# Capsule routing on eight cores: three row gathers under way, remainders on GpSimd, the table behind the rows, smaller parameters

### What is the reference?

```python
def reference(seq, emb_table, s_w, s_b):          # N_ITEMS 12500, HIDDEN 128, SEQ 200, K 4, ITERS 3, BATCH 512
    mask = (seq != 0)
    u = emb_table[seq] @ s_w + s_b                 # -> (b, K, s, HIDDEN)
    capsule_b = zeros((b, K, s))
    for _ in range(ITERS):
        capsule_b = where(mask == 0, -10000.0, capsule_b)
        c = softmax(capsule_b, axis=1)
        v = squash(einsum('bks,bksd->bkd', c, u))
        capsule_b = capsule_b + einsum('bksd,bkd->bks', u, v)
    w = softmax(einsum('bd,bkd->bk', emb_table[seq[:, -1]], v), axis=-1)
    final = einsum('bk,bkd->bd', w, v)
    return final @ emb_table.T
```

### Which lines change?

Three gathers are under way instead of two. GpSimd makes the first remainder of a tile itself, one tile at a time, between two gathers, and VectorE's `split_rest` stages go. All table pieces are issued behind the rows. The parameters shrink from 898 KB to about 330 KB: the transposed weights are made on TensorE and copied by ScalarE, the bias is spread over the partitions by a matmul with a row of ones, and the bias and the table's row 0 come as one row. The stages are listed anew.

```diff
 TABLE_PIECES = 20
-EARLY_PIECES = 4
-ROWS_UNDER_WAY = 2
-PARAMS = {"w": K * D, "wT": K * D, "bias_all": K * D, "bias_rows": D, "bias_col": K, "row0": D}
+EARLY_PIECES = 0
+ROWS_UNDER_WAY = 3
+PARAMS = {"w": K * D, "bias_rows": D, "bias_col": K}
+ROW_PARAMS = {"bias": K * D, "row0": D}
...
 ORDER_TEXT = """
...
-share_bias:1.2
-sum:1.2 final:0.2 capsules:1.2 final_copy:0.2 score:0.0 square:1.2 one_plus:1.2 log:1.2 match:1.2 score:0.1 length:1.2
-score_copy:0.0 denominator:1.2 inverse:1.2 score:0.2 factor:1.2 score_copy:0.1 attend:1.2 match_sum:1.2 score_copy:0.2
...
+add_parts:1.1 masked_sum:1.1 final:0.2 scale:1.1 accumulate:1.1 final_copy:0.2 score:0.0 peak:1.1 shift:1.1 exp:1.1
+score:0.1 score_copy:0.0 total:1.1 invert:1.1 score:0.2 coefs:1.1 score_copy:0.1 coef_low:1.1 routes:1.1 shares:1.1
+score_copy:0.2 share_bias:1.2 sum:1.2 capsules:1.2 score:0.3 square:1.2 match:1.2 log:1.2 score:0.4 one_plus:1.2
...
 # SyncE
-            sp.wait_ge(weights_landed, 16)
+            sp.wait_ge(weights_landed, 32)
             for i in range(TABLE_PIECES):
                 if i == EARLY_PIECES:
                     wait_rows(sp, GROUPS * TILES)
...
 # GpSimd
-            for n in range(GROUPS * TILES):
+            for n in range(GROUPS * TILES + ROWS_UNDER_WAY):
                 g, t = divmod(n, TILES)
-                if n >= ROWS_UNDER_WAY:
-                    before = n - ROWS_UNDER_WAY
+                before = n - ROWS_UNDER_WAY
+                if before >= 0:
                     pool.wait_ge(rows_landed[before % (ROWS_UNDER_WAY + 1)], 16 * (before // (ROWS_UNDER_WAY + 1) + 1))
-                nc.gpsimd.indirect_dma_start(
-                    out=exact[:, n, 0, :], out_offset=None, in_=table,
-                    in_offset=bass.IndirectOffsetOnAxis(ap=index[:, g, t:t + 1], axis=0)
-                ).then_inc(rows_landed[n % (ROWS_UNDER_WAY + 1)], 16)
+                if n < GROUPS * TILES:
+                    nc.gpsimd.indirect_dma_start(
+                        out=exact[:, n, 0, :], out_offset=None, in_=table,
+                        in_offset=bass.IndirectOffsetOnAxis(ap=index[:, g, t:t + 1], axis=0)
+                    ).then_inc(rows_landed[n % (ROWS_UNDER_WAY + 1)], 16)
+                if before >= 0:
+                    nc.gpsimd.tensor_tensor(exact[:, before, 1, :], exact[:, before, 0, :], high_half(exact[:, before, 0, :]),
+                                            ALU.subtract).then_inc(rest_ready, 1)
...
 # ScalarE
             act.dma_start(params[:, :], params_in).then_inc(weights_landed, 16)
+            act.dma_start(row_params[:, :], row_params_in).then_inc(weights_landed, 16)
...
-            nc.scalar.activation(bias_gram[:, :, 0:D], bias_all.rearrange("p (k e) -> p k e", k=K), ACT.Copy, scale=down
+            act.wait_ge(w_turned, 1)
+            nc.scalar.copy(wT[:, :], logits_ps[0][:, :]).then_inc(w_turn_copied, 1)
+            act.wait_ge(bias_spread_over, 1)
+            nc.scalar.activation(bias_gram[:, :, 0:D], logits_ps[1][:, :].rearrange("p (k e) -> p k e", k=K), ACT.Copy, scale=down
...
 # VectorE
-                if stage == "split_rest":
-                    b, here = g * BLOCKS + i, tiles_of(g, i)
-                    wait_rows(dve, tiles_to(g, i))
-                    nc.vector.tensor_tensor(exact[:, here, 1, :], exact[:, here, 0, :], high_half(exact[:, here, 0, :]), ALU.subtract
-                                            ).then_inc(rest_ready, 1)
-                elif stage == "split_low":
-                    b, here = g * BLOCKS + i, tiles_of(g, i)
-                    dve.wait_ge(rest_ready, b + 1)
+                if stage == "split_low":
+                    here = tiles_of(g, i)
+                    dve.wait_ge(rest_ready, tiles_to(g, i))
...
 # TensorE
-            pe.wait_ge(weights_landed, 16)
+            pe.wait_ge(weights_landed, 32)
+            for k in range(K):
+                here = slice(k * D, (k + 1) * D)
+                last = nc.tensor.transpose(logits_ps[0][:, here], w[:, here], ident)
+            last.then_inc(w_turned, 1)
+            pe.wait_ge(ones_ready, 1)
+            mm(logits_ps[1][:, :], ones_row[:, :], bias_row, True, True).then_inc(bias_spread_over, 1)
+            pe.wait_ge(w_turn_copied, 1)
             for k in range(K):
                 here = slice(k * D, (k + 1) * D)
                 last = mm(logits_ps[0][:, here], wT[:, here], wT[:, here], True, True)
             last.then_inc(gram_ready, 1)
+            pe.wait_ge(grams_copied, 2)
```

More of the change, by code:

```diff
@@ L101 @@
 ORDER_TEXT = """
[L102 to L121, removed]
@@ L122 @@
-log:0.2 shift:1.1 length:0.2 one_plus:0.2 exp:1.1 denominator:0.2 inverse:0.2 total:1.1 factor:0.2 attend:0.2
-invert:1.1 match_sum:0.2 coefs:1.1 least:0.2 coef_low:1.1 attention:0.2 routes:1.1 shares:1.1 gain:0.2 share_bias:1.2
-sum:1.2 final:0.2 capsules:1.2 final_copy:0.2 score:0.0 square:1.2 one_plus:1.2 log:1.2 match:1.2 score:0.1 length:1.2
-score_copy:0.0 denominator:1.2 inverse:1.2 score:0.2 factor:1.2 score_copy:0.1 attend:1.2 match_sum:1.2 score_copy:0.2
-score:0.3 least:1.2 attention:1.2 score:0.4 score_copy:0.3 gain:1.2 score:0.5 score_copy:0.4 final:1.2 score_copy:0.5
@@ L127 @@
-score:0.6 final_copy:1.2 score:1.0 score_copy:0.6 score:1.1 score_copy:1.0 score:1.2 score_copy:1.1 score:1.3
-score_copy:1.2 score:1.4 score_copy:1.3 score:1.5 score_copy:1.4 score:1.6 score_copy:1.5 score_copy:1.6
+newest:0.0 masked_first:0.0 newest_copy:0.0 share_bias:0.0 split_low:0.0 turn:0.0 turn_copy_even:0.0 first:0.0
+turn_copy_odd:0.0 masked_first:1.0 share_bias:1.0 split_low:0.1 turn:0.1 turn_copy_even:0.1 first:0.1
+turn_copy_odd:0.1 split_low:0.2 turn:0.2 turn_copy_even:0.2 first:0.2 turn_copy_odd:0.2 split_low:0.3 first:0.3
@@ new lines @@
+turn:0.3 turn_copy_even:0.3 first:0.4 sum:0.0 capsules:0.0 split_low:0.4 turn:0.4 high:0.0 turn_copy_odd:0.4 mid:0.0
+low:0.0 spread_bias:0.0 square:0.0 turn_back:0.0 log:0.0 one_plus:0.0 back_copy:0.0 length:0.0 project:0.0
+denominator:0.0 inverse:0.0 factor:0.0 spread_factor:0.0 add_parts:0.0 masked_sum:0.0 split_low:1.0 scale:0.0 turn:1.0
+peak:0.0 shift:0.0 turn_copy_even:1.0 first:1.0 exp:0.0 turn_copy_odd:1.0 total:0.0 invert:0.0 coefs:0.0 coef_low:0.0
+routes:0.0 shares:0.0 share_bias:0.1 sum:0.1 split_low:1.1 capsules:0.1 turn:1.1 high:0.1 mid:0.1 turn_copy_even:1.1
@@ new lines @@
+first:1.1 turn_copy_odd:1.1 square:0.1 spread_bias:0.1 low:0.1 log:0.1 one_plus:0.1 turn_back:0.1 length:0.1
+denominator:0.1 back_copy:0.1 inverse:0.1 factor:0.1 project:0.1 spread_factor:0.1 masked_sum:0.1 split_low:1.2
+add_parts:0.1 turn:1.2 scale:0.1 turn_copy_even:1.2 first:1.2 turn_copy_odd:1.2 accumulate:0.1 split_low:1.3 peak:0.1
+first:1.3 shift:0.1 turn:1.3 exp:0.1 total:0.1 turn_copy_even:1.3 invert:0.1 first:1.4 coefs:0.1 sum:1.0 capsules:1.0
+split_low:1.4 coef_low:0.1 turn:1.4 high:1.0 shares:0.1 mid:1.0 routes:0.1 low:1.0 square:1.0 turn_copy_odd:1.4
@@ new lines @@
+turn_back:1.0 log:1.0 one_plus:1.0 sum:0.2 spread_bias:1.0 back_copy:1.0 length:1.0 project:1.0 denominator:1.0
+inverse:1.0 factor:1.0 spread_factor:1.0 add_parts:1.0 masked_sum:1.0 share_bias:0.2 scale:1.0 capsules:0.2 peak:1.0
+shift:1.0 exp:1.0 square:0.2 total:1.0 invert:1.0 log:0.2 coefs:1.0 length:0.2 coef_low:1.0 match:0.2 routes:1.0
+shares:1.0 one_plus:0.2 denominator:0.2 inverse:0.2 factor:0.2 attend:0.2 share_bias:1.1 sum:1.1 capsules:1.1
+match_sum:0.2 high:1.1 mid:1.1 low:1.1 square:1.1 least:0.2 turn_back:1.1 spread_bias:1.1 log:1.1 one_plus:1.1
@@ new lines @@
+back_copy:1.1 length:1.1 project:1.1 attention:0.2 denominator:1.1 inverse:1.1 factor:1.1 gain:0.2 spread_factor:1.1
+add_parts:1.1 masked_sum:1.1 final:0.2 scale:1.1 accumulate:1.1 final_copy:0.2 score:0.0 peak:1.1 shift:1.1 exp:1.1
+score:0.1 score_copy:0.0 total:1.1 invert:1.1 score:0.2 coefs:1.1 score_copy:0.1 coef_low:1.1 routes:1.1 shares:1.1
+score_copy:0.2 share_bias:1.2 sum:1.2 capsules:1.2 score:0.3 square:1.2 match:1.2 log:1.2 score:0.4 one_plus:1.2
+length:1.2 score_copy:0.3 denominator:1.2 inverse:1.2 factor:1.2 score:0.5 score_copy:0.4 attend:1.2 match_sum:1.2
@@ L129 @@
+score_copy:0.5 score:0.6 least:1.2 attention:1.2 score_copy:0.6 gain:1.2 final:1.2 final_copy:1.2 score:1.0 score:1.1
+score_copy:1.0 score:1.2 score_copy:1.1 score:1.3 score_copy:1.2 score:1.4 score_copy:1.3 score:1.5 score_copy:1.4
+score:1.6 score_copy:1.5 score_copy:1.6
 """
@@ L135, in schedule, with capsule_routing @@
     return [(stage, int(g), int(j)) for stage, g, j in entries]
-def capsule_routing(nc, seq_in, table, tableT, params_in, consts_in, out):
+def capsule_routing(nc, seq_in, table, tableT, params_in, row_params_in, consts_in, out):
     USERS, SEQ = seq_in.shape
@@ L143, in capsule_routing @@
     PARAM, PARAM_COLS = columns(PARAMS)
+    ROW_PARAM, ROW_PARAM_COLS = columns(ROW_PARAMS)
     CONST, CONST_COLS = columns(constant_columns(USERS))
@@ L171, in capsule_routing @@
         consts = sb("consts", [P, CONST_COLS])
```

(26 more changed lines are left out.)

### Where does the old version spend its time?

How to read it: one execution, slowest core, us unless ns; L and a number is a source line. 1 busy time by engine, 2 the same in 40 slices (tenths; PEclk the granted TensorE clock), 3 DMA queues, 4 the chain that set the end, 5 groups by cost and what they waited for, 6 DMA issues and landing times.

```text
span 126.4 us, 2559 instructions; the slowest of 8 cores (123.7 to 126.4 us)
## 1 busy us (share of the span) xinstructions
PE 71.5 (57%) x860; PEld 47.1 (37%) x860; DVE 48.1 (38%) x181; ACT 27.1 (21%) x85; POOL 32.0 (25%) x37
## 2 busy tenths in 40 slices
PE   0003910079704557860535798998893599999400
PEld 0003810066504334750532474886581552222000
DVE  1475400231304425606623166587646622303100
ACT  4121320011100204010110124302413333652200
POOL 0032421555555655554556200000000000000000
PEclk9999995555555555555555555555555555999975
DMA  0194782111111111211110158999960001369990
GB/s 14 26 262 118 168 194 106 42 42 38 35 36 42 36 27 40 47 42 44 42 40 27 42 135 151 239 274 295 314 231 0 8 0 73 145 219 224 188 176 11
DMA packets 6418, 13.24 MB, mean 105 GB/s; under 512 B 1264, under 2 KB 3056, under 8 KB 6400
## 3 DMA queue, kind: packets, MB, share of 16 engines
q1 hardware_dynamic: 5056, 9.65, 29.1%
q0 software_dynamic: 1056, 2.13, 6.8%
q10 hardware_dynamic: 288, 1.23, 3.8%
HBM read 9.81 MB, written 3.20 MB: 103 GB/s over the span
## 4 chain that ended last, share of the span: by engine, by line
PE 30%; issue 20%; DMA 17%; DVE 15%; POOL 5%; another core or an unknown queue 3%; ACT 2%; DVEq 1%; SPq 0%; POOLq 0%; ACTq 0%
DMA exact<-in_table,index 15%; PE turned L906 10%; PE sums_bank L906 7%; PE capsules_bank L906 6%; POOL exact L475 5%; PE logits_ps L906 4%; PE turned L966 3%; DMA seq<-in_seq 2%; DVE exact L700 1%; DVE step_logits L761 1%; DVE top L658 1%; DVE keys L660 1%; DVE outst L818 1%; DVE exact L706 1%
## 5 line engine op out<-in xcount | busy, mean ns | idle before, releaser
L475 POOL DMA_INDIRECT exact<-in_table,index x32 | 30.8, 961 | 32.3 <-DMA exact<-in_table,index 16.9
L966 PE MATMUL turned<-ident,exact 128*128 128x128 bf16 x96 | 12.1, 308 | 15.6 <-DVE exact L706 15.3
L966 PEld LDWEIGHTS turned<-ident,exact 128*128 128x128 bf16 x96 | 9.3, 139 | 20.4 <-issue 20.3
L700 DVE TENSOR_TENSOR exact<-exact 128x512 f32<-128x512 f32 (+1 forms) x10 | 5.8, 584 | 23.5 <-DMA exact<-in_table,index 23.5
L906 PE MATMUL turned<-tableT_sb,final 128*32 128x448 f32 (+1 forms) x112 | 14.2, 630 | 0.5 <-issue 0.2
L534 ACT COPY partsT<-turned 128x384 f32<-128x384 f32 x8 | 3.8, 479 | 38.6 <-PE turned L966 38.6
L906 PE MATMUL sums_bank<-even_coef,exact 128*128 128x2 bf16 (+1 forms) x92 | 5.4, 183 | 8.2 <-DVE exact L706 6.6
L906 PE MATMUL sums_bank<-coef_parts,exact 128*128 128x16 f16 x192 | 6.4, 174 | 5.3 <-issue 3.3
L906 PEld LDWEIGHTS sums_bank<-even_coef,exact 128*128 128x128 bf16 (+1 forms) x92 | 5.2, 127 | 9.0 <-issue 9.0
L906 PEld LDWEIGHTS sums_bank<-coef_parts,exact 128*128 128x128 bf16 x192 | 5.8, 104 | 6.8 <-issue 6.7
L714 DVE COPY partsT<-turned 128x384 f32<-128x384 f32 x8 | 4.4, 554 | 8.4 <-PE turned L966 4.6
(11 more groups left out here) (114 smaller groups left out, 92.3 us busy)
## 6 DMA issues: line engine op xcount, KB each, us to landing
tableT_sb<-in_tableT SPq DMA_DIRECT2D x20, 312.5 KB, 8.0
scores<-outst SPq DMA_DIRECT2D x12, 224.0 KB, 4.1
params<-in_params ACTq DMA_DIRECT2D x1, 898.0 KB, 6.9
exact<-in_table,index POOLq DMA_INDIRECT x32
scores<-outst SPq DMA_DIRECT2D x2, 218.5 KB, 4.7
consts<-in_consts ACTq DMA_DIRECT2D x1, 306.0 KB, 2.9
seq<-in_seq SPq DMA_DIRECT2D x2, 25.0 KB, 2.6
newest<-in_table,newest_index POOLq DMA_INDIRECT x1, 5.5
```

The lines of the kernel that those rows point to most:

```text
L475: nc.gpsimd.indirect_dma_start(out=exact[:, n, 0, :], out_offset=None, in_=table, in_offset=bass.IndirectOffsetOnAxis(ap=index[:, g, t:t + ...
L700: nc.vector.tensor_tensor(exact[:, here, 1, :], exact[:, here, 0, :], high_half(exact[:, here, 0, :]), ALU.subtract).then_inc(rest_ready, 1)
L966: last = nc.tensor.transpose(dst[:, j * P:(j + 1) * P], part(g * TILES + pair * PAIR + j // X_PARTS, j % X_PARTS), ident16[:, :])
```

### What were the times without the change?

| | |
|---|---|
| time, median of 3 runs (lowest to highest) | 127.66 us (127.39 to 127.89) |
| profiled execution, its own time | 128.04 us |
| its span on the slowest core (core 3) | 126.4 us |
| spans of the eight cores | 123.7 to 126.4 us |
| busy: TensorE, VectorE, ScalarE, GpSimd | 71.5, 48.1, 27.1, 32.0 us |
| mean granted TensorE clock, cores 0 to 7 | 0.676, 0.981, 0.646, 0.630, 0.655, 0.975, 0.978, 0.970 |
| the chain that ended last: row gathers (DMA), GpSimd's issue of them | 15%, 5% of the span |

### What was predicted before the run?

The rows were taken to bound the kernel as far as the change acts; the second routing at 97.0 instead of 99.80 us and 0.94 off the tail took 3.7 us off 127.66, giving 124.0 us, range 119.8 to 127.6.

### Did it help?

Faster: a run takes 3.9% less time than it did.

The changed kernel takes 123.51 us (median of five, 121.68 to 124.43) against 127.66 us on the same chip: ratio 0.9613, 95% interval 0.9548 to 0.9679. Ratios are of the fast executions alone (here 121.68 and 123.31 us; the two medians by themselves give 0.9675), and none is given where half or more of a run's executions have cores of die 0 some 10 to 35 us late.

What follows compares the result with a forecast made beforehand.

Steps and rivals of the forecast that it cites:

- The first gathers: Start of the row fetch: with three under way and no table pieces beside them, fourth gather at about 15.7 us, before 21.65.
- GpSimd's step: From the fourth gather on, GpSimd's own work sets the pace: 1.21 us plus remainder of 0.36 to 0.54, about 1.7 us.
- The feared clash over SBUF: Strongest way to slower: remainder sharing SBUF with VectorE costs GpSimd 0.8 us, step 2.0, end about 132.4 us; slower overall 0.15.
- When the table lands: All twenty table pieces follow the rows and take 25.6 us at about 300 GB/s, so the table lands at 92.3 us.
- What holds the second routing of group 1: On TensorE, table landing at 92.3 us, then three score chunks (4.71 us), so the routing starts at 97.0 instead of 99.80.
- The tail: End of the kernel, after group 1's second routing: one further score chunk leaves it, 0.94 us less.

### Why the sum came out right, with two steps wrong

The main cause of the 3.9% is that the first gathers no longer share the DMA engines with table pieces. Moving the table behind the rows, alone, in the kernel before, started the fourth gather at 17.0 instead of 20.7 us on core 2, its slowest, and gave a ratio of 0.9664 (0.9613 to 0.9716), against 0.9613 (0.9548 to 0.9679) for the whole change. With the old order of stages put back the changed kernel still had 0.9498 (0.9433 to 0.9563), so the order is not the source. The other parts are not idle, though, and do not simply add up: with two gathers under way in place of three, and the rest of the change kept, the ratio was 0.9887 (0.9813 to 0.9961).

- **The first gathers** (fourth expected at 15.7 us): it started at 15.66, against 21.65 before. Right.
- **GpSimd's step** (expected 1.7 us, with 0.36 to 0.54 for the remainder): a remainder takes 0.413 us and the mean step is 1.62. Right in mechanism, a little long: the issue time between remainder and gather is 0.16 us, not 0.27, so the plain step is 1.54. The Trainium skill's GPSIMD Engine Reference (side-by-side cycle accounting) puts a two-input operation of 2048 columns at 1.96 times VectorE's time; this trace has 0.413 against 0.18 us per tile, 2.3 times, with VectorE taking up to four tiles at once, and the measured price is the one that counts here.
- **The feared clash over SBUF** (0.8 us a remainder): on core 3 it lengthened one remainder, to 0.58 instead of 0.41 us, while VectorE's next split took 0.82 instead of 0.69. The Trainium skill's GPSIMD Engine Reference (specifications) says that GpSimd's SBUF interfaces are shared with VectorE and names contention with VectorE instructions that have two SBUF inputs, as a split has; the trace agrees, at that price. More was lost elsewhere: five gathers that started 0.05 to 0.06 us after VectorE had begun a split took 1.19 to 1.46 us instead of 0.95, 2.0 us in all, which is most of what parts the mean step of 1.62 from 1.54. All eight cores show at least these five; no run tests what makes them longer.
- **When the table lands** (expected 92.3 us): by 88 on core 3. The last gather started 2.3 us earlier than forecast, and the transfer took about 24 us instead of 25.6, at some 300 GB/s for most of it.
- **What holds the second routing of group 1** (the table, so a start at 97.0): this step failed on the core that sets the time. Core 3 started its scores at 95.43 us when group 0's final vectors were ready, over 7 us after the table, and the routing at 99.45: VectorE had waited 5.8 and 4.2 us while gathers were under way, and core 6, with its last gather at the same time and without these waits, started that routing at 93.82. On cores 4 to 7 the step was right in what holds the routing, and the table came sooner than forecast: TensorE waited 2.3 to 4.0 us for it, started the routing at 93.5 to 95.3, and these cores ended at 115.5 to 118.2 us. With two gathers under way and the rest of the change kept, the wait for the table was 4.2 to 5.5 us on seven cores and the ratio only 0.9887.
- **The tail** (0.94 us less, one chunk): mis-sized. From the routing to the end it was 26.6 us before (99.80 to 126.4) and 22.35 after (99.45 to 121.8), 4.25 less. I had charged the three chunks ahead of the routing and forgotten to take them out from behind it. The clock is in this number too: TensorE was granted 0.50 of its clock (1.2 GHz) until 107.9 us before, and after 1.00 (2.4 GHz) from 98.8 us on but for 109.0 to 112.4, and the routing's 48 matmuls took 1.65 and 1.36 us; no run separates the two. This error and the one before it nearly cancel: 2.45 us late at the routing, 3.3 us better behind it.

The forecast of 124.0 us against 123.51 is thus partly luck.

What stays open is why VectorE and TensorE stumble on die 0 (cores 0 to 3). The pace of the gathers bears on it: with the remainder back on VectorE, and so a gather every 1.21 us, TensorE did one matmul every 2.9 us on core 1 and all executions took 146 to 148 us, while the cores of die 1 ended at 112 us with gathers every 1.27 to 1.34 us. With a useless remainder back as a brake, a step of about 1.6 us, half of the executions fell to 123 to 126 us. With three gathers at such steps, cores of die 0 were 10 us late or more in 8 of 22 executions of four kernels (in none of the five of the changed kernel itself, which ran on another chip than the rest); with two under way in none of 29, those of the kernel before included. But gathers are not the whole of it: the last of them started at 49.82 us on core 1, their data had landed by 53, and the crawl ended at 58.75; with the old order put back the profiled execution had three under way and none of these waits; and with two under way the kernel before shows waits of 3.8 and 4.55 us of this kind on core 3. What holds the engines up was not found; whether the recording of the trace plays a part was not tested.

### What carries over to other kernels?

A transfer that is needed late belongs behind the small transfers that are needed first: taking 1.25 MB of early table away, alone, brought the fourth gather 3.6 to 4.9 us earlier. How much of that reaches the last gather is a question of the pace in between: 3.3 to 5.4 us on six cores, but 1.5 and 1.2 us on the two slowest. When it moves back, look at what the order of a queue puts behind it: scores listed ahead of a routing made the table's landing a gate of 4.2 to 5.5 us on seven of eight cores with two gathers under way, and no such wait was seen in the old order. And when a forecast moves work ahead of a point, take it out from behind that point in the same sum, and read every core, since here a wait on one die set the time while the other die was bound by something else.

### What did the runs show that was not expected?

An engine that issues no gather nearly stood still while they were under way, on one die only: with three gathers under way at a step of 1.21 us TensorE of core 1 did four matmuls in 10 us where core 4, at the same granted clock of 2.4 GHz (1.00 in that stretch) and the same 53 GB/s of DMA, did 125. GpSimd's 0.41 us of arithmetic between two gathers, meant to relieve VectorE, also spaced the gathers to 1.62 us; with it moved back to VectorE the kernel took 146.8 us, against 129.5 for the kernel before on the same chip. And a gather that starts just behind the start of a VectorE split takes 1.19 to 1.46 us of GpSimd instead of 0.95, on every core of the changed kernel.
